# A decoder layer's first attention: where TensorE waits for the query tile of a unit's maxima

**Profile.** One profiled execution on the slowest core, in us unless ns is written; L12 is line 12 of the kernel. 1 busy time (PEld: TensorE's weight loads), 2 busy tenths in 40 slices (PEclk: granted clock), 3 DMA queues, 4 the chain that ended last, 5 costly groups with the idle time before them and its releaser, 6 DMA issues.

```text
span 251.4 us, 6130 instructions; the slowest of 8 cores (250.0 to 251.4 us)
## 1 busy us (share of the span) xinstructions
PE 234.7 (93%) x2597; PEld 195.2 (78%) x2597; DVE 143.9 (57%) x291; ACT 113.8 (45%) x180; POOL 150.8 (60%) x82
## 2 busy tenths in 40 slices
PE   1989999999999989999999999999999999989994
PEld 1979988888778767678999887777876657868783
DVE  2646754567766762274734466665675237999332
ACT  2383522554665544505259545777664852010000
POOL 5099773347699632105269999888895996050500
PEclk9999999999999999999999999999999999999999
DMA  6999719842022200018960578122225110000022
GB/s 128 335 334 330 255 58 244 234 164 59 31 86 83 82 8 0 3 25 294 293 226 3 138 212 256 67 86 87 86 63 192 13 73 0 3 0 0 0 84 86
DMA packets 9119, 29.66 MB, mean 118 GB/s; under 512 B 1146, under 2 KB 1540, under 8 KB 9092
## 3 DMA queue, kind: packets, MB, share of 16 engines
q1 hardware_dynamic: 8496, 28.22, 37.4%
q10 hardware_dynamic: 596, 1.05, 1.2%
HBM read 28.22 MB, written 1.05 MB: 116 GB/s over the span
## 4 chain that ended last, share of the span: by engine, by line
PE 69%; DVE 11%; POOL 7%; ACT 6%; issue 4%; DMA 3%; POOLq 0%; ACTq 0%; DVEq 0%
PE acc L846 11%; PE acc L848 9%; PE acc L847 9%; PE acc L1022 8%; PE heads L962 6%; PE heads L1007 5%; PE acc L868 3%; PE heads L848 3%; PE heads L846 3%; PE heads L847 3%; DMA w_raw<-in_chunks 3%; DVE mx L773 3%; ACT probs_a L543 2%; POOL w_lo L363 2%; ACT probs_b L543 2%
## 5 line engine op out<-in xcount | busy, mean ns | idle before, releaser
L363 POOL TENSOR_TENSOR w_lo<-w_raw,w_hi 128x1024 fp32r<-128x1024 f32 x43 | 102.1, 2391 | 63.1 <-ACT w_hi L503 55.4
L503 ACT ACTIVATE w_hi<-w_raw 128x1024 fp32r<-128x1024 f32 x43 | 44.5, 1059 | 5.5 <-POOL w_raw L453 3.7
L846 PE MATMUL acc<-ht_hi,w_hi 128*128 128x256 f32 x144 | 43.3, 301 | 1.1 <-DVE ht_lo L661 1.0
L773 DVE TENSOR_REDUCE mx<-heads 128x4 fp32r<-128x1024 f32 (+1 forms) x32 | 33.5, 1088 | 17.5 <-PE heads L962 9.5
L847 PE MATMUL acc<-ht_hi,w_lo 128*128 128x256 f32 x144 | 40.6, 282 | 0.0
L848 PE MATMUL acc<-ht_lo,w_hi 128*128 128x256 f32 x144 | 40.6, 282 | 0.0
L846 PEld LDWEIGHTS acc<-ht_hi,w_hi 128*128 128x128 f32 x144 | 27.3, 190 | 5.6 <-issue 4.4
L847 PEld LDWEIGHTS acc<-ht_hi,w_lo 128*128 128x128 f32 x144 | 27.4, 191 | 0.2
L848 PEld LDWEIGHTS acc<-ht_lo,w_hi 128*128 128x128 f32 x144 | 27.4, 190 | 0.0
L543 ACT ACTIVATE probs_a<-heads 128x1024 f32<-128x1024 f32 (+1 forms) x16 | 13.8, 915 | 17.2 <-PE heads L1013 13.1
L543 ACT ACTIVATE probs_b<-heads 128x1024 f32<-128x1024 f32 (+1 forms) x16 | 13.8, 916 | 10.6 <-PE heads L1013 7.6
(11 more groups left out here) (213 smaller groups left out, 494.0 us busy)
## 6 DMA issues: line engine op xcount, KB each, us to landing
w_raw<-in_chunks SPq DMA_DIRECT2D x43, 512.0 KB, 5.9
xres<-in_x SPq DMA_DIRECT2D x4, 256.0 KB, 5.7
c_raw_lo<-in_ctx SPq DMA_DIRECT2D x2, 512.0 KB, 9.0
out_x<-xres ACTq DMA_DIRECT2D x4, 256.0 KB, 2.6
bo_sb<-in_bo SPq DMA_DIRECT2D x1, 512.0 KB, 8.6
c_raw_hi<-in_chunks SPq DMA_DIRECT2D x1, 512.0 KB, 7.8
c_raw_lo<-in_chunks SPq DMA_DIRECT2D x1, 512.0 KB, 8.5
h_raw_hi<-in_chunks SPq DMA_DIRECT2D x1, 512.0 KB, 7.3
```

The lines of the kernel that those rows point to most:

```text
L363: tensor_tensor(lo, raw_place(c), hi.bitcast(FP32), ALU.subtract).then_inc(lo_split[PLACE[c]], 1)
L503: return nc.scalar.activation(dst, src, ACT.Copy)
L773: nc.vector.reduce_max(mx[n % 2][:, qt, :].rearrange("p (g d) -> p g d", d=HD)[:, :, 0], by_block_of_heads[:, :, qt, 0:nk], AX.X).then_inc ...
L846: high = nc.tensor.matmul(dst, left[0], right[0], start=first, stop=False)
```

**Old kernel.**

| what | before |
|---|---|
| median of 3 runs | 252.94 us (252.92 to 252.97) |
| the profiled execution | 253.18 us |
| its span, slowest core | 251.4 us (cores 250.0 to 251.4) |
| TensorE busy | 234.7 us, 93% |
| VectorE busy | 143.9 us, 57% |
| ScalarE busy | 113.8 us, 45% |
| GpSimd busy | 150.8 us, 60% |
| granted TensorE clock | 1.0 on all cores |

**Reference program.**

```python
x = x + attn(layernorm(x))          # rope on q and k, causal mask, softmax(q k / sqrt(32)) v, then Wo
x = x + xattn(layernorm(x), ctx)    # keys and values from ctx, no mask, biases on q, k, v, o
x = x + fp8_linear(layernorm(x))    # activations quantised by blocks of 128 columns
```

**Patch.** In the maxima of a unit, the two waits for the high and the low part of the query tile move behind the first four mask products. These multiply an identity with the mask and do not read the query tile. The waits for the keys (first unit only), for the maxima read before and for the exps stay in front. In the second attention there are no mask products, and the two waits come behind the other waits of the same function.

```diff
             def maxima(attn, u):
 
                 causal, n, t = attn == 0, unit_of(attn, u), TILE[f"Q{attn}.{u}"]
-                pe.wait_ge(hi_ready, t + 1)
-                pe.wait_ge(lo_ready, t + 1)
                 if u == 0:
 
                     pe.wait_ge(keys_act, (attn + 1) * K_CHUNKS)
...
                     for g in range(G):
                         nc.tensor.matmul(by_block_of_heads[:, g, 0, 0:P], identb[:, :], mask_qk[:, :],
                                          start=True, stop=False)
+                pe.wait_ge(hi_ready, t + 1)
+                pe.wait_ge(lo_ready, t + 1)
                 for qt in range(2):
                     nk = (qt + 1) * P if causal else S
                     for i, (a, b) in enumerate(PRODUCTS):
```

**Effect.** Change in run time: -0.72%.

| what | before | changed |
|---|---|---|
| median of 6 runs | 252.93 us | 251.10 us |
| ratio, 95% interval | | 0.9928 (0.9917 to 0.9940) |
| profiled execution | 253.18 us | 251.03 us |
| span, slowest core | 251.4 us | 249.2 us (cores 248.5 to 249.2) |
| TensorE busy | 234.7 us | 233.9 us |

The kernel became faster by 1.83 us, or 0.7%. Neither is part of the change.

A forecast was written before the change was run, and what follows sets the result against it. The prediction took TensorE to set the pace in the first attention. Six units at an estimated 0.27 us each give 1.6 us, so 252.94 - 1.6 = 251.3 us, with a range of 250.8 to 252.1 us.

The forecast's parts named there:

- What ends the stop: First attention, before the mask products: the stop shown as "issue", 1.4 us over six units, ends with VectorE's low part.
- The size: First attention, masks run while the low part is made: up to 0.33 us won per unit, estimated at 0.27 us.
- some hundredths for the restart: Behind the masks: the first fp32 load can no longer run ahead under them, lowering 0.33 us to 0.27 us per unit.
- Six units, and the gains add up: First attention: six units give 1.6 us, the first two nothing; an earlier unit brings the next low part earlier through the exps.
- Nearly all reaches the end: After the first attention: TensorE is on the path that follows, so nearly all of 1.6 us reaches the end.
- The way to the other side: Maxima, all eight units: passing waits costs 0.19 to 0.25 us a second time, about 254.5 us; slower by over 0.2%: 0.03.

**Why the prediction was right.**

**The main cause.** The first attention lost time in six of its eight units because TensorE had reached its mask products and was held until VectorE had made the low part of a query tile, which they do not read. The change runs the four mask products during that wait. This shortened the first attention from 57.64 to 56.00 us (1.64 us). A further 0.19 us came from the second attention (83.64 to 83.45 us), which has no mask products. The sum is the measured 252.93 - 251.10 = 1.83 us.

**What ends the stop.** The prediction read the low part behind a stop that the profile called "issue", because the masks' loads began 0.08 us after VectorE was done. Right, and shown twice. With the wait for the low part left in front and only the high part's moved, the first attention took 57.50 us and the profile itself named VectorE's low part as what ended the stop. With the low part made early (a quarter of the columns), the kernel with its waits in front lost nearly all of its stops (at most 0.05 us left in five of the six) and took 55.55 us, and the change was then worth 0.25 us in that stage instead of 1.64 us.

**The size.** The prediction took 0.33 us of mask work per unit, less some hundredths for the restart, 0.27 us, times six: 1.6 us. Right: the first product came 0.42 us after the low part before and 0.15 us after it in the changed kernel. The terms read off now are 0.34 us of mask work hidden, less 0.04 us because the wait was passed on more slowly (0.11 to 0.12 us from the low part's end to the next load instead of 0.07 to 0.08), less 0.03 us because the product stands that far behind its own weight load.

The reason given for these hundredths was wrong, though, and their size right by luck. The prediction said that the first fp32 load could no longer run ahead under the masks. It had not run ahead before either. In unit 2 (counted from 0) of the kernel before:

```profile
47.26 0.19 PEld L848 LDWEIGHTS acc<-ht_lo,w_hi 128*128 128x128 f32 x1
...
48.15 0.76 PEld L962 LDWEIGHTS heads<-keys,part 32*128 32x128 f32 x24
```

The first load behind the masks starts at 48.15, at the same time as its product. The Trainium skill (Perfetto Trace Analysis, Tensor Engine Instruction) says that TensorE can pull weight loads ahead of matmuls in flight; the trace agrees in the projection, where the load at 47.26 starts 0.11 us ahead of its product at 47.37, but shows no such lead behind the masks. The hundredths are the price of where the wait stands: with the two moved waits in the other order the product started together with its load, 0.06 us behind the low part, and the first attention took 55.51 us instead of 56.00 us.

The gain is also larger than the 1.4 us that the profile's view of waits gave for the six stops in front of the masks. That view counts the projection's last product as busy for 0.28 us, though the next could follow after 0.12 us. By the starts of the products the stop was 0.47 - 0.12 = 0.35 us in unit 2 and up to 0.41 us in units 3 to 6.

**Six units, and the gains add up.** Right: the time from one unit's copy of its maxima to the next one's fell from 8.20 to 8.26 us to 7.93 to 8.00 us for units 2 to 6 and from 8.95 to 8.66 us for unit 7, by 0.26 to 0.29 us each, while it stayed 7.53 us from the first unit to the second. The exps, the high and the low part hang on the scores before, so they moved along.

**Nearly all reaches the end.** Right: from the last unit of the second attention to the end it took 56.8 to 57.0 us in both kernels, on all cores but one.

**The way to the other side.** The prediction's rival was that the stop is the cost of passing waits and would be paid twice, giving 254.5 us. It didn't happen, but it held something true that the prediction did not use: waits that are already over can cost time, too.

**What it missed.** Besides the reason for the hundredths, it had no term for the second attention, although the two waits move there as well. With the change in the first attention alone, the second took 83.68 us, as before; with the change in both, 83.45 us. The predicted 251.3 us was therefore 0.2 us above the measured 251.1 us.

**What to carry to other kernels.**

When an engine stops in front of instructions that do not need what it waits for, move the wait to the first one that does; the gain is the smaller of the stop and the work that now fills it, less some hundredths of a us for passing the wait, and it is won once for each stop that recurs in a dependent loop. A stop that the profile puts down to "issue" can still be a semaphore: compare its end with the ends of all that the instruction waits for. Measure it between the starts of products, as their shown durations overlap. Where several waits stand in front of one instruction on the path, their order is worth a trial: here it was best when the wait that ends last sat on the waiting product itself. The order must be read from the built program and not from the source.

**What the runs showed of the hardware.**

Waits that are already over are not always free. I had not expected the order among waits for one instruction to count at all. The listing of the built program does not keep the written order, and it packs the waits: the last one sits on the waiting product itself, the others in separate instructions ahead of it, up to two in each. Read with it, the time from the end of the work that is waited for last (bold) to the weight load that waits; brackets enclose the waits of one separate instruction:

| kernel and place | built order of the waits | instructions to pass behind the bold one, the product's own included | us |
|---|---|---|---|
| high part's wait moved alone, first attention | (exp, max), **low** | 0 | 0.05 to 0.06 |
| low written before high, behind the masks | (high), **low** | 0 | 0.05 to 0.06 |
| before, first attention | (max), (exp, **low**), high | 1 | 0.06 to 0.08 |
| changed, second attention | (high), (low, **exp**), max | 1 | 0.06 to 0.07 |
| changed, behind the masks | (**low**), high | 1 | 0.11 to 0.12 |
| before, second attention | (max), (**exp**, low), high | 1 | 0.11 to 0.12 |
| high part's wait moved alone, second attention | (**exp**), (high, max), low | 2 | 0.22 to 0.23 |

The rows are from units in which the wait sets the start: 2 to 7 of the first attention (4 to 7 in the second row, as the masks set it in units 2 and 3), 2 to 6 of the second. In the rows with 0 the product starts together with its load, to 0.01 us; in all the others it starts 0.03 to 0.04 us behind it.

The exps' end and the product's load in one unit of the second attention, before (158.56 to 158.68):

```profile
156.62 1.94 ACT L543 ACTIVATE probs_b<-heads 128x1024 f32<-128x1024 f32 x2 [0.87 <-PE heads L1007]
...
158.68 0.81 PEld L962 LDWEIGHTS heads<-keys,part 32*128 32x128 f32 x24 [0.38 <-issue]
```

Changed (156.58 to 156.65):

```profile
154.64 1.94 ACT L543 ACTIVATE probs_b<-heads 128x1024 f32<-128x1024 f32 x2 [0.87 <-PE heads L1007]
...
156.65 0.81 PEld L962 LDWEIGHTS heads<-keys,part 32*128 32x128 f32 x24 [0.34 <-issue]
```

With only the high part's wait moved (158.34 to 158.57):

```profile
156.40 1.94 ACT L543 ACTIVATE probs_b<-heads 128x1024 f32<-128x1024 f32 x2 [0.87 <-PE heads L1007]
...
158.57 0.81 PEld L962 LDWEIGHTS heads<-keys,part 32*128 32x128 f32 x24 [0.50 <-issue]
```

That the order alone makes the difference is shown: the changed kernel and the one with low written before high differ in nothing else, and stand 0.49 us apart in the first attention. That it is the separate instructions that cost is what the table suggests: 0.05 us with none behind the last to end, 0.22 us with two. With one it is 0.07 us where the bold wait is the second of its pair, and 0.11 to 0.12 us where it is the first or alone, so the place within the instruction seems to count as well; no run tried that by itself. The Trainium skill (Advanced Engine Details and Errata, Network/Comms) gives 50 to 100 ns for a sequencer's reading of a semaphore's value; the steps of the table, 0.02 to 0.11 us, are of about that size, but no run here shows that such a read is what they consist of.

The granted clock was 1.0 before and 0.998 to 1.0 after, so none of the 1.83 us comes from it.
